# Order of the probability transposes against two projection pieces in a graph attention kernel

## The chip, the cores and the metric

The kernel runs on one core of one Trainium2 chip. The metric is the device time of one execution in microseconds (us). Before the change it is 728.45 us, the median of 3 runs (728.12 to 730.07).

The engines are TensorE (PE in the profile; PEld is its weight load), VectorE (DVE), ScalarE (ACT), GpSimd (POOL) and SyncE (SP). Each works through its own instructions in the order of its program, and they wait for one another by semaphores.

## The reference

There are 32 graphs of 256 nodes with 384 features. The layer is attention with six heads of 64 features, masked by an adjacency matrix, then a residual sum and a layer norm over the features:

```python
q = _heads(x @ Wq + bq); k = _heads(x @ Wk + bk); v = _heads(x @ Wv + bv)
scores = einsum('bhqd,bhkd->bhqk', q, k) / sqrt(64)
bias = where(adj, 0.0, -9e15)[:, None]
probs = softmax(scores + bias, axis=-1)
ctx = einsum('bhqk,bhkd->bhqd', probs, v)          # heads put side by side again
out = _layernorm(x + (ctx @ Wf + bf), axis=-1)
```

All is float32. The projections and the scores are taken from operands that are split into a high part and a low part, three products for one.

## The kernel before

The work is tiled in 16 pairs of graphs (512 tokens). A pair has six units, u = 0 to 5: unit u holds two heads (c = u // 2) of one graph of the pair (g = u % 2). All pairs are written out one behind the other; there is no loop on the chip.

One unit goes through all engines. PE computes the scores (`scores`, L700 to L718) into two score banks. VectorE adds the mask, takes the row minimum and writes to `probs` (`mask_scores`, L553 to L567). ScalarE takes the exponential of the four tiles of 128 x 256 and their row sums (`exps`, L434 to L441). VectorE inverts the sums (`invert_sums`, L569), once for all four tiles. GpSimd multiplies the four tiles (`scale_probs`, L362). PE transposes them, eight transposes of 128 x 128, four for each head; a head's four wait for the scaling of its two tiles (`turn_probs`, L720 to L730). ScalarE copies the two transposed banks to `probs_t` (`copy_turned`, L443 to L449). Later PE multiplies with v (`times_v`, L732), two units at a time, in units 1, 3 and 5.

Between these steps PE runs pieces of the projections of other pairs, by the table `WORK` (L93 to L100). A piece is named by its kind: "q", "k", "v" project tokens of the next pair, "o" is the output projection of the pair before last (or of the last), and "x" transposes the input of the pair after next. `WORK[u]` has three lists. In most units list 0 and list 1 have one piece each; unit 5 has two x pieces in list 0 and, in list 2, the third x piece and an o piece:

```python
([("q", 1, 2, 1)], [("k", 1, 2, 0)], [("v", 1, 3, 1)]),                        # unit 4
([("x", 2, 0, 0), ("x", 2, 1, 1)], [], [("x", 2, 2, 0), ("o", -1, 0, 1)]),     # unit 5
```

The last number of a piece is its bank, 0 or 1. A piece waits until the piece that had its bank before has been taken out (`make_next`, L800 to L805). Taking out (`take`) is ScalarE's high part (L464 to L481) and then VectorE's low part (L600 to L612) for x, q and k; ScalarE alone for v; VectorE alone for o. Pairs 14 and 15 have tables of their own with less work (L101 to L113), and pair 0 and pair 1 lack the o pieces of pairs that do not exist. The units 0 and 1 of pair 0 have been started ahead of the pairs.

The order around the change is written out by hand in `turn` of each engine. PE (L788 to L827) runs scores of u, list 0, transposes of unit u-1, list 1, `times_v`, list 2. ScalarE (L483 to L517) takes two or three exponentials of u, the takes of list 0, the other exponentials, the copies of unit u-1, the takes of list 1; in unit 5 exponentials and takes alternate and the copies stand before the last exponentials. VectorE (L637 to L660) masks u, takes list 0, inverts the sums of u, takes list 1, and so on. In unit 2 VectorE also computes moments of an earlier pair, and in unit 4 it normalises one. GpSimd (L395 to L410) scales u and, in units 0 and 1, builds the mask of the next pair, for which it waits for the adjacency data. SyncE (L290 to L323) stacks the q and k of the next pair by DMA; for this it waits for the low parts (L293) and for scores of the pair before (L294).

Of the kernel before, what the change touches and what calls it, by code (L numbers as in the profile page):

```python
# [67 lines left out]
def graph_attention(nc, x, adj, wq, bq, wk, bk, wv, bv, wf, bf, out):  # L68
# [8 lines left out]
    UNITS = 2 * C  # L77
# [60 lines left out]
    with ExitStack() as ctx:  # L138
# [289 lines left out]
        @block.scalar  # L428
        def _(act):
            def split_weight(n):  # L430
                act.wait_ge(w_loaded[n], 16)
                nc.scalar.copy(w_high[:, n], w_raw[n]).then_inc(w_high_ready, 1)  # L432

            def exps(i, u, tiles=range(TILES)):  # L434

                for k in tiles:
                    at = u * TILES + k
                    act.wait_ge(masked, i.count(UNITS * TILES, at + 1))
                    tile = probs[:, u % 2, k]
                    nc.scalar.activation(tile, tile, ACT.Exp, bias=low_col[:, at:at + 1], scale=-1.0,  # L440
                                         accum_out=sum_col[:, at:at + 1]).then_inc(exp_done, 1)  # L441

            def copy_turned(i, u):  # L443


                wait(act, pv_done, i.count(UNITS, u - 3))
                for h in range(2):
                    act.wait_ge(p_turned, i.count(2 * UNITS, 2 * u + h + 1))
                    nc.scalar.copy(probs_t[:, turned_slot(i, u), h], turned_bank[h][:]).then_inc(pt_ready, 1)  # L449

            def context_high(i, c):
                act.wait_ge(pv_done, i.count(UNITS, 2 * c + 2))
                nc.scalar.activation(ctx_high[:, i.par, c], ctx_bank[:], ACT.Identity,  # L453
                                     bias=bv_col[:, c:c + 1]).then_inc(ctx_high_ready, 1)

            def last_context_high(g):

                part = slice(g * S, (g + 1) * S)
                last = Pair(0, PAIRS - 1)
                act.wait_ge(pv_done, last.count(UNITS, 2 * C - 1 + g))  # L460
                nc.scalar.activation(ctx_high[:, last.par, C - 1, part], last_ctx_bank[g][:, part], ACT.Identity,
                                     bias=bv_col[:, C - 1:C]).then_inc(ctx_high_ready, 1)

            def take(kind, j, n, bank):  # L464
                if kind == "x":
                    act.wait_ge(x_turned, j.count(C, n + 1))
                    nc.scalar.copy(xt_high[:, n], proj_bank[bank][:]).then_inc(xt_high_ready, 1)
                elif kind in "qk":
                    act.wait_ge(qk_done, j.count(2 * C, 2 * n + "qk".index(kind) + 1))
                    if kind == "q":  # L470

                        if n < 2:
                            wait(act, stacked[n + 1], stack_count(j.plus(-1)))
                        else:
                            act.wait_ge(stacked[0], stack_count(j))
                    part, column = (0, bq_col) if kind == "q" else (2, bk_col)
                    nc.scalar.activation(qk_flat[:, flat_slot(j, n), part], proj_bank[bank][:], ACT.Identity,  # L477
                                         bias=column[:, n:n + 1]).then_inc(qk_high_ready, 1)
                elif kind == "v":
                    act.wait_ge(v_done, j.count(T, n + 1))  # L480
                    nc.scalar.copy(v_sb[:, j.par, n], proj_bank[bank][:, 0:D]).then_inc(v_ready, 1)  # L481

            def turn(i):  # L483
                follows = not isinstance(i.m, int) or i.off >= 1

                def take_all(u, at):
                    for piece in work(i, u, at):
                        take(*piece)

                for u in range(UNITS):  # L490
                    begun = not follows and u < 2
                    if u == 5:
                        exps(i, u, (0,))
                        for piece, tile in zip(work(i, u, 0), (1, 2)):
                            take(*piece)
                            exps(i, u, (tile,))
                        rest = range(1 + len(list(work(i, u, 0))), TILES)
                        copy_turned(i, u - 1)
                        exps(i, u, rest)
                    else:  # L500
                        split = 3 if u % 2 == 0 else 2
                        if not begun:
                            exps(i, u, range(split))
                        take_all(u, 0)
                        if not begun:
                            exps(i, u, range(split, TILES))
                        if u:
                            if u != 1 or follows:
                                copy_turned(i, u - 1)
                        elif follows:  # L510
                            copy_turned(i.plus(-1), UNITS - 1)
                        take_all(u, 1)
                    if u == 1 and follows:
                        context_high(i.plus(-1), C - 1)
                    if u in (3, 5):
                        context_high(i, u // 2 - 1)
                    take_all(u, 2)  # L517

            act.dma_start(w_raw[WQ], weights[WQ]).then_inc(w_loaded[WQ], 16)
            take("x", Pair(0, 0), *FIRST[0][2:])  # L520
            split_weight(WQ)
            for kind, j, n, bank in FIRST[1:3]:
                take(kind, Pair(0, j), n, bank)
            split_weight(WK)

            act.wait_ge(bias_loaded, 64)
            for kind, j, n, bank in FIRST[3:5]:
                take(kind, Pair(0, j), n, bank)
            split_weight(WV)
            for kind, j, n, bank in FIRST[5:11]:  # L530
                take(kind, Pair(0, j), n, bank)
            first = Pair(0, 0)
            exps(first, 0)
            for kind, j, n, bank in FIRST[11:13]:
                take(kind, Pair(0, j), n, bank)
            split_weight(WF)
            for kind, j, n, bank in FIRST[13:]:
                take(kind, Pair(0, j), n, bank)
            copy_turned(first, 0)
            exps(first, 1)  # L540
            turns(act, turn)
            copy_turned(Pair(0, PAIRS - 1), UNITS - 1)
            for g in range(2):
                last_context_high(g)
# [145 lines left out]
        def _(pe):  # L690
# [97 lines left out]
            def turn(i):  # L788
                peeled = isinstance(i.m, int)

                if peeled and i.off == PAIRS - 1:
                    held = {0: ("k", i, 2), 1: ("o", i.plus(-2), 0)}
                elif not peeled or i.off >= 2:
                    held = {0: ("x", i.plus(1), 2), 1: ("o", i.plus(-2), 0)}
                elif i.off == 1:
                    held = {0: ("x", Pair(0, 2), 2), 1: ("x", Pair(0, 2), 1)}
                else:
                    held = {0: ("x", Pair(0, 1), 2), 1: ("x", Pair(0, 1), 1)}

                def make_next(pieces):  # L800
                    for kind, j, n, bank in pieces:

                        pe.wait_ge(*emptied(*held[bank]))
                        make(kind, j, n, bank)
                        held[bank] = (kind, j, n)  # L805

                if peeled and i.off == 1:

                    pe.wait_ge(w_ready[WF], 1)
                for u in range(UNITS):  # L810
                    begun = peeled and i.off == 0 and u < 2
                    if not begun:
                        scores(i, u)
                    make_next(work(i, u, 0))
                    if u:
                        if not begun:
                            turn_probs(i, u - 1)
                    elif not peeled or i.off >= 1:
                        turn_probs(i.plus(-1), UNITS - 1)
                    make_next(work(i, u, 1))  # L820
                    if u in (3, 5):
                        times_v(i, u - 3)
                        times_v(i, u - 2)
                    elif u == 1 and (not peeled or i.off >= 1):
                        times_v(i.plus(-1), UNITS - 2)
                        times_v(i.plus(-1), UNITS - 1)
                    make_next(work(i, u, 2))  # L827
# [79 lines left out]
```

## Time and profile before

| | |
|---|---|
| median of 3 runs | 728.45 us (728.12 to 730.07) |
| the profiled execution | 729.37 us |
| its span in the profile | 727.6 us |
| mean granted clock of TensorE | 0.993 |
| PE busy | 703.4 us, 97% of the span |
| PEld, DVE, ACT, POOL busy | 84%, 54%, 61%, 40% |

The time of an execution is a little longer than the span that the profile covers. The busy time of PE says that it nearly always has a matmul under way; the chain of work that ended last and the time lines say whether it waits. In a time line a row gives start and length in us, the engine, the line and operation, what it writes and reads, and how many alike follow one another (x8); in brackets stands how long the engine had been idle and which engine's work ended that.

### The profile page before, as it was taken

To read this page: it belongs to the slowest core of one execution; us is meant where nothing else is said; L and a number is where in the kernel's file an instruction comes from. 1 tells how busy PE (TensorE), PEld (TensorE's weight loads), DVE (VectorE), ACT (ScalarE), POOL (GpSimd) and SP (SyncE) were. 2 spreads that over 40 slices of the span, in tenths; PEclk is the share of its full clock that TensorE was granted. 3 is DMA by queue.
4 is the path that set the end of the run, shared out by engine and by line. 5 is a ranking of instruction groups with operands and counts; after the bars stand their busy time and mean duration, and the time that the engine had idled before them with its cause. 6 is when DMAs were issued, how large, how long until landed. Compare 5 with 4: busy or idle time off the path is not lost.

```text
span 727.6 us, 13262 instructions
## 1 busy us (share of the span) xinstructions
PE 703.4 (97%) x4512; PEld 610.6 (84%) x4512; DVE 389.6 (54%) x1316; ACT 445.5 (61%) x1222; POOL 290.4 (40%) x522
## 2 busy tenths in 40 slices
PE   5879999999999999999999999999999999999995
PEld 4768788888888888889888888888888888888884
DVE  3243445565554664556465555655555465546576
ACT  3445776666665757566665656656566575656661
POOL 1222334343534434343443533435253434434662
PEclk9989999999999999999999999999999999999999
DMA  7784775767477656757766576666747766666402
GB/s 234 174 212 100 171 185 138 166 176 188 121 188 176 183 135 168 184 131 190 172 171 176 141 186 160 181 147 175 189 106 202 174 164 171 152 140 151 131 33 99
DMA packets 66515, 117.20 MB, mean 161 GB/s; under 512 B 16656, under 2 KB 41872, under 8 KB 66448
## 3 DMA queue, kind: packets, MB, share of 16 engines
q1 hardware_dynamic: 66048, 115.77, 63.3%
q8 instruction: 36, 0.59, 0.3%
q10 hardware_dynamic: 400, 0.59, 0.2%
q14 instruction: 31, 0.25, 0.1%
HBM read 28.25 MB, written 12.58 MB: 56 GB/s over the span
## 4 chain that ended last, share of the span: by engine, by line
PE 91%; ACT 3%; DVE 2%; DMA 2%; SPq 1%; POOL 1%; issue 1%; POOLq 0%; DVEq 0%
PE proj_bank L697 51%; PE score_bank L715 12%; PE ctx_bank L745 12%; PE turned_bank L728 11%; PE proj_bank L757 3%; ACT probs L440 1%; DMA x_raw<-in_x_dram 1%; PE turned_bank L697 1%; DMA adj_raw<-in_adj_dram 1%; DVE stats L626 1%; PE score_bank L855 0%; POOL probs L368 0%; ACT w_high L432 0%; SPq L300 0%; POOL w_low L373 0%
## 5 line engine op out<-in xcount | busy, mean ns | idle before, releaser
L368 POOL TENSOR_SCALAR probs<-probs,inv_col 128x256 f32<-128x256 f32 x384 | 183.7, 498 | 380.6 <-DVE inv_col L572 380.4
L440 ACT ACTIVATE probs<-probs,low_col 128x256 f32<-128x256 f32 x384 | 192.3, 502 | 123.3 <-DVE low_col L564 123.3
L564 DVE CUSTOM_DVE_ANT_0 probs<-score_bank,mask 128x256 f32<-128x256 f32 x384 | 139.4, 420 | 36.0 <-PE score_bank L715 36.0
L715 PEld LDWEIGHTS score_bank<-qk_stack 128*128 128x128 f32 x768 | 101.3, 189 | 12.4 <-issue 12.1
L715 PE MATMUL score_bank<-qk_stack 128*128 128x256 f32 x768 | 110.4, 286 | 0.0
L449 ACT COPY probs_t<-turned_bank 128x512 f32<-128x512 f32 x192 | 101.4, 578 | 5.1 <-PE turned_bank L728 5.1
L728 PE MATMUL turned_bank<-ident,probs 128*128 128x128 f32 x768 | 101.7, 276 | 2.6 <-POOL probs L368 2.5
L728 PEld LDWEIGHTS turned_bank<-ident,probs 128*128 128x128 f32 x768 | 90.4, 142 | 10.5 <-POOL probs L368 3.7
L745 PE MATMUL ctx_bank<-probs_t,v_sb 128*64 128x256 f32 x760 | 92.6, 385 | 0.0
L697 PE MATMUL proj_bank<-xt_high,w_high 128*128 128x512 f32 x276 | 84.5, 415 | 2.9 <-DVE xt_low L603 1.2
L576 DVE SCALAR_TENSOR_TENSOR ctx_low<-ctx_bank,bv_col,ctx_high 128x512 fp32r<-128x512 f32 x47 | 35.3, 751 | 88.1 <-ACT ctx_high L453 88.1
L697 PE MATMUL proj_bank<-xt_low,w_high 128*128 128x512 f32 x276 | 78.7, 394 | 0.0
L697 PE MATMUL proj_bank<-xt_high,w_low 128*128 128x512 f32 x276 | 78.1, 391 | 0.0
L745 PEld LDWEIGHTS ctx_bank<-probs_t,v_sb 128*64 128x64 f32 x760 | 50.3, 136 | 30.9 <-issue 10.4
L440 ACT ACTIVATION_READ_ACCUMULATOR probs<-probs,low_col 128x1 f32 x384 | 72.3, 188 | 0.0
L609 DVE SCALAR_TENSOR_TENSOR qk_flat<-proj_bank,bq_col,qk_flat 128x512 fp32r<-128x512 f32 x46 | 34.5, 751 | 60.7 <-ACT qk_flat L477 60.7
L453 ACT ACTIVATE ctx_high<-ctx_bank,bv_col 128x512 fp32r<-128x512 f32 x47 | 32.4, 689 | 54.4 <-PE ctx_bank L745 54.4
L697 PE MATMUL proj_bank<-w_high,xt_high 128*128 128x384 f32 x186 | 63.9, 344 | 0.0
L697 PE MATMUL proj_bank<-w_high,ctx_high 128*128 128x384 f32 x180 | 63.1, 351 | 0.0
L697 PEld LDWEIGHTS proj_bank<-xt_low,w_high 128*128 128x128 f32 x276 | 52.5, 190 | 12.2
L697 PE MATMUL proj_bank<-w_high,xt_low 128*128 128x384 f32 x186 | 62.7, 337 | 0.0
L697 PE MATMUL proj_bank<-w_low,xt_high 128*128 128x384 f32 x186 | 62.4, 336 | 0.0
(100 smaller groups left out, 992.3 us busy)
## 6 DMA issues: line engine op xcount, KB each, us to landing
qk_stack<-qk_flat SPq DMA_DIRECT2D x96, 384.0 KB, 4.0
qk_stack<-qk_flat SPq DMA_DIRECT2D x288, 128.0 KB, 3.8
x_raw<-in_x_dram SPq DMA_DIRECT2D x16, 768.0 KB, 5.1
out_dram<-y_sb SPq DMA_DIRECT2D x15, 768.0 KB, 3.6
resid<-in_x_dram SPq DMA_DIRECT2D x14, 768.0 KB, 5.1
adj_raw<-in_adj_dram SPq DMA_DIRECT2D x16, 128.0 KB, 4.9
out_dram<-y_sb SPq DMA_DIRECT2D x4, 192.0 KB, 2.0
y_sb<-in_L_gnn_Wq_dram ACTq DMA_DIRECT2D x1, 576.0 KB, 6.3
```

The costliest lines, as they stand in the source:

```text
L368: nc.gpsimd.tensor_scalar(tile, tile, inv_col[:, at:at + 1], 1.0, ALU.mult, ALU.mult).then_inc(scaled, 1)
L440: nc.scalar.activation(tile, tile, ACT.Exp, bias=low_col[:, at:at + 1], scale=-1.0, accum_out=sum_col[:, at:at + 1]).then_inc(exp_done, 1)
L449: nc.scalar.copy(probs_t[:, turned_slot(i, u), h], turned_bank[h][:]).then_inc(pt_ready, 1)
L453: nc.scalar.activation(ctx_high[:, i.par, c], ctx_bank[:], ACT.Identity, bias=bv_col[:, c:c + 1]).then_inc(ctx_high_ready, 1)
L564: nc.vector.tensor_tensor_reduce(out=probs[:, u % 2, k], in0=score_bank[(2 * u + h) % 3][:, q * S:(q + 1) * S], in1=mask[:, i.par, (u % 2) ...
L576: nc.vector.scalar_tensor_tensor(out=ctx_low[:, i.par, c], in0=ctx_bank[:], scalar=bv_col[:, c:c + 1], in1=ctx_high[:, i.par, c].bitcast(F ...
L609: nc.vector.scalar_tensor_tensor(out=qk_flat[:, slot, low], in0=proj_bank[bank][:], scalar=column[:, n:n + 1], in1=qk_flat[:, slot, high]. ...
L697: last = nc.tensor.matmul(bank_ap, stationary, moving, start=(n == 0), stop=(n == len(terms) - 1))
L715: mm = nc.tensor.matmul(banks[h][:, q * S:(q + 1) * S], qk_stack[:, c, h, 0, rows], qk_stack[:, c, h, part, keys], start=part == 1, stop=p ...
L728: mm = nc.tensor.transpose(turned_bank[h][:, at:at + P], probs[:, u % 2, h * QT + q, k * P:(k + 1) * P], ident[:])
L745: mm = nc.tensor.matmul(bank[d, g * S:(g + 1) * S], v_sb[:, i.par, g * QT + k, feats], probs_t[:, turned_slot(i, u), h, k * S:(k + 1) * S] ...
L757: mm = nc.tensor.transpose(full[:, t * P:(t + 1) * P], x_raw[:, j.par, t, tokens], ident[:])
```

## The change

PE runs the transposes of unit u-1 directly behind the scores of u, and list 0 and list 1 of the pieces behind them. ScalarE copies the transposed banks of unit u-1 before the exponentials of unit u. Nothing else is moved, and the instructions are the same.

```diff
@@ ScalarE: turn
                 for u in range(UNITS):
                     begun = not follows and u < 2
+                    if u:
+                        if u != 1 or follows:
+                            copy_turned(i, u - 1)
+                    elif follows:
+                        copy_turned(i.plus(-1), UNITS - 1)
                     if u == 5:
                         exps(i, u, (0,))
                         for piece, tile in zip(work(i, u, 0), (1, 2)):
                             take(*piece)
                             exps(i, u, (tile,))
                         rest = range(1 + len(list(work(i, u, 0))), TILES)
-                        copy_turned(i, u - 1)
                         exps(i, u, rest)
                     else:
                         split = 3 if u % 2 == 0 else 2
...
                         if not begun:
                             exps(i, u, range(split, TILES))
-                        if u:
-                            if u != 1 or follows:
-                                copy_turned(i, u - 1)
-                        elif follows:
-                            copy_turned(i.plus(-1), UNITS - 1)
                         take_all(u, 1)
@@ PE: turn
                     if not begun:
                         scores(i, u)
-                    make_next(work(i, u, 0))
                     if u:
                         if not begun:
                             turn_probs(i, u - 1)
                     elif not peeled or i.off >= 1:
                         turn_probs(i.plus(-1), UNITS - 1)
+                    make_next(work(i, u, 0))
                     make_next(work(i, u, 1))
```

## Rows read from the trace of the kernel before

**Rows 1.** The page's part 4, the chain that ended last, by engine:
```profile
PE 91%; ACT 3%; DVE 2%; DMA 2%; SPq 1%; POOL 1%; issue 1%; POOLq 0%; DVEq 0%
```

**Rows 2.** Busy time by stretch: length, busy PE, PEld, DVE, ACT, POOL, clock, DMA:
```profile
40.00:58.00 18.00, 14.84 (x67) 12.29 (x66) 6.45 (x23) 9.04 (x24) 4.94 (x10) 0.87 0.86 210
...
72.50:89.00 16.50, 15.27 (x113) 12.27 (x111) 8.82 (x33) 11.74 (x34) 4.31 (x9) 1.00 0.68 166
...
335.00:378.40 43.40, 43.40 (x284) 37.83 (x283) 24.11 (x83) 27.45 (x76) 17.91 (x33) 1.00 0.66 167
```

**Rows 3.** Time line of PE, unit 5 of a pair inside the loop:
```profile
328.40 1.11 PE L715 MATMUL score_bank<-qk_stack 128*128 128x256 f32 x8
329.35 1.03 PE L757 MATMUL proj_bank<-ident,x_raw 128*128 128x128 f32 x8
330.22 1.04 PE L728 MATMUL turned_bank<-ident,probs 128*128 128x128 f32 x8
...
333.48 0.42 PE L697 MATMUL proj_bank<-w_high,ctx_high 128*128 128x384 f32 x1
```

**Rows 4.** Time lines of PE and ScalarE, the last transposes and their copies:
```profile
711.95 1.23 PE L728 MATMUL turned_bank<-ident,probs 128*128 128x128 f32 x8
...
712.64 1.17 ACT L449 COPY probs_t<-turned_bank 128x512 f32<-128x512 f32 x2 [1.75 <-PE turned_bank L728]
```

**Rows 5.** Time lines of ScalarE, VectorE and GpSimd in the unit 5 of rows 3:
```profile
331.36 0.57 ACT L467 CAST xt_high<-proj_bank 128x512 fp32r<-128x512 f32 x1
...
332.33 1.06 ACT L449 COPY probs_t<-turned_bank 128x512 f32<-128x512 f32 x2
333.27 0.53 ACT L440 ACTIVATE probs<-probs,low_col 128x256 f32<-128x256 f32 x1
...
331.96 0.69 DVE L603 TENSOR_TENSOR xt_low<-proj_bank,xt_high 128x512 fp32r<-128x512 f32 x1 [0.28 <-ACT xt_high L467]
...
334.20 1.85 POOL L368 TENSOR_SCALAR probs<-probs,inv_col 128x256 f32<-128x256 f32 x4 [4.10 <-DVE inv_col L572]
```

**Rows 6.** The chain in order of time (start, length): one q piece behind scores:
```profile
119.10 2.08 PE proj_bank L697 x9
```

**Rows 7.** Time lines of GpSimd and PE in pair 0, unit 2:
```profile
50.09 0.62 POOL L359 TENSOR_SCALAR mask<-adj_raw 128x512 f32<-128x512 uint8 x1 [16.49 <-DMA adj_raw<-in_adj_dram]
...
51.79 2.03 PE L728 MATMUL turned_bank<-ident,probs 128*128 128x128 f32 x8 [2.54 <-POOL probs L368]
```

**Rows 8.** Time line of PE: scores in pairs 1, 14 and 15; the last row transposes:
```profile
85.17 1.12 PE L715 MATMUL score_bank<-qk_stack 128*128 128x256 f32 x8
...
88.96 1.21 PE L715 MATMUL score_bank<-qk_stack 128*128 128x256 f32 x8
...
661.30 1.11 PE L715 MATMUL score_bank<-qk_stack 128*128 128x256 f32 x8
...
666.66 1.21 PE L715 MATMUL score_bank<-qk_stack 128*128 128x256 f32 x8
...
672.71 1.12 PE L715 MATMUL score_bank<-qk_stack 128*128 128x256 f32 x8
...
678.23 1.12 PE L715 MATMUL score_bank<-qk_stack 128*128 128x256 f32 x8
...
683.22 1.12 PE L715 MATMUL score_bank<-qk_stack 128*128 128x256 f32 x8
...
690.16 1.21 PE L715 MATMUL score_bank<-qk_stack 128*128 128x256 f32 x8
...
695.23 1.12 PE L715 MATMUL score_bank<-qk_stack 128*128 128x256 f32 x8
...
700.60 1.21 PE L715 MATMUL score_bank<-qk_stack 128*128 128x256 f32 x8
...
704.00 1.20 PE L715 MATMUL score_bank<-qk_stack 128*128 128x256 f32 x8
...
706.61 1.34 PE L728 MATMUL turned_bank<-ident,probs 128*128 128x128 f32 x8
```

## The prediction

> **What bounds the kernel now.** Read the chain of the work that ended last first: TensorE (PE) holds nine tenths of it [rows 1]. Then the busy time of each engine by stretch. From 335 to 378.4 us, one pair of the loop, PE is busy for all 43.40 us at full clock [rows 2]. Its idle time lies in the first 89 us (for example 18.00 - 14.84 and 16.50 - 15.27 us in the two stretches shown) and in the tail. So inside the loop nothing is to be gained by starting work earlier; a reordering can only add waits, or leave things as they are. What has to be found is the slack of each wait that the change tightens. For that I read the time lines of PE and of the engines that feed it.
>
> **What the change does to the chains.** I call scores S, transposes T. In unit u, PE ran S(u), first piece, T(u-1), second piece. Now it runs S(u), T(u-1), first piece, second piece. No instruction is added or removed. ScalarE now waits for T(u-1) and copies it before the exponentials of u; it works in order, so behind this wait stand all exponentials of u, the takes of the pieces, and through them VectorE's low halves and reciprocal, and GpSimd's scaling. The moved steps issue no DMA. SyncE's stacking waits for scores of a running pair besides the low halves (L293 and L294), and is used a pair later; I cost it at nothing; were that cover gone, every microsecond of lateness would show in the next pair.
>
> Two things follow. T(u-1) loses the first piece as time in which scaling could finish. And a closed loop appears: T(u-1), copies, exponentials of u, reciprocal, scaling of u, T(u).
>
> **The loop, step by step.** In unit 5, S to the next step is 329.35 - 328.40 = 0.95 us [rows 3]; so T starts at S+0.95. A T that is awaited shows how soon a copy can follow: 711.95 to 712.64, 0.69 us [rows 4]; the next ScalarE instruction behind two copies starts 0.94 after them (332.33 to 333.27) [rows 5]. So exponentials start at S+0.95+0.69+0.94 = S+2.6. The last of four starts 3 x 0.5 later; the scaling 0.93 behind that (333.27 to 334.20) [rows 5], so at S+5.0. It takes 1.85 for four tiles [rows 5]; T's first half needs two tiles (S+6.0), its second half all four (S+6.9). Unhindered, the second half is due four transposes after T's start, 0.4 (eight of x take 330.22 - 329.35 = 0.87 [rows 3]), so at S+length+1.35. Thus a unit shorter than about 5.55 us makes the next T wait. Units with a q piece among the exponentials scale later, at about S+5.8: T ends at S+1.75, the piece takes 2.08 [rows 6], plus some 0.3 until it is seen, plus its activation, priced as the cast of the same size (0.57), plus one exponential. In the loop they hold a third piece besides, and about 1 us is left.
>
> **Inside the loop: unit 5.** Here eight x transposes go from before T to behind it, and the piece o follows, which needs bank 1 empty, that is the second x tile's low half. Before: cast of it at 331.36, low half 331.96 to 332.65, PE's o at 333.48: 0.8 us spare [rows 3, 5]. Now: T at 329.35, copies from 330.04, exponentials from 330.98, then exponential, cast, exponential (0.97 for one such couple, 331.36 to 332.33, plus 0.5), so the second cast starts at 332.45, not 331.36 [rows 5]. Its low half ends 1.29 later (331.36 to 332.65), at 333.74, and PE can go on just behind that, 0.3 us later than 333.48. The exponentials themselves end only 0.1 later, since the copies were among them already. The price is 0.32 us in each of 13 pairs (those that have both x and o): 4.2. Bounds: 0 if the copy follows T by less than I took, 0.5 (6.5 in all) if the semaphores cost some 0.05 more at each of four steps. I take the rows' value. The other five units come out with 0.3 us or more to spare on every bank; I cost them at nothing.
>
> **The start.** In pair 0 the mask of pair 1 waits for adjacency data until 50.09, the scaling of unit 1 stands behind it on GpSimd, and T(1) starts at 51.79 whatever is done elsewhere [rows 7]. The piece q filled part of this wait, PE idled 2.54 us nonetheless. Now q comes behind T: a piece of 2.08 [rows 6] no longer hidden, +2.1. In pair 1 unit 1 has no piece and lasts 88.96 - 85.17 = 3.79 [rows 8]; the next T's second half is due at 3.79+1.35 = 5.1 and ready at 6.9, a wait of 1.8 that q (2.08) covered before. In unit 0 of this pair PE waited 1.2 us (16.50 - 15.27 in that stretch [rows 2]) with q for x; T now runs in that wait but waits itself, so I give back only 0.2. Together +1.6 (bounds 1.2 and 2.0).
>
> **The tail.** From pair 14 on the units are short. Lengths from the starts of S [rows 8]: 5.36, 6.05, 5.52, then in pair 15 4.99, 6.94, 5.07, 5.37, 3.40. By the loop: T in unit 4 of pair 14 waits 0.5 (length 5.36, its v take delays scaling to S+5.4); unit 5, behind a unit whose q is then late and whose scaling runs beside the normalisation, 0.7; in pair 15, T(0) behind 4.99 us waits 0.5, T(2) behind 5.07 us with a v take 0.9, and T(4) behind only 3.40 us 2.65, of which the old order paid some 0.4 (T from 706.61 lasts 1.34 instead of 1.04 [rows 3, 8]); 0.2 of that comes back, since T(5), 1.23 long [rows 4], no longer waits. Sum 0.5+0.7+0.5+0.9+2.0 = 4.6, bounds 3.6 and 5.6.
>
> **Sum.** Against the profiled execution's 729.37 us (span 727.6): 2.1+1.6+4.2+4.6 = 12.5, so 741.9. The median of the runs lies 0.9 lower, so 741.0 there. Bounds together: 2.0+1.2+0+3.6 = 6.8 and 2.2+2.0+6.5+5.6 = 16.3, that is 735 to 745.
>
> **Rivals.** First, the loop hides unit 5: PE goes on without the 0.3, only start and tail pay, 2.1+1.6+4.6 = 8.3, so 736.7. For it: the margin is of the size of what I read off; against: every one of four durations comes from a row.
>
> Second, the clock. PE idle for 2.54 us before 51.79 came back at half speed: eight transposes took 2.03 instead of 1.04, and the stretch's granted clock is 0.87, between the levels 1.2 and 2.4 GHz [rows 2, 3, 7]. An idle time of 1.23 us (16.50 - 15.27) left the clock at 1.00 [rows 2]. The new waits before T(4) in pair 15 (about 1.8) and in pair 1 lie between. If the clock fell at both, each costs between 1.0 (T alone) and 18 x 0.13 = 2.3: about +3, 744. The Trainium skill (TensorE: Matmul & The Clock Gate, "Why this matters for your kernels") tells to avoid idle gaps between bursts of matmuls, since they return the clock to its lower level; the rows agree for 2.54 us, and nothing here shows it at 1.8.
>
> Third, the loop binds everywhere: if each pass took about 1.3 us more than I add up, all units would wait some 0.3, 84 units of the 14 full pairs, +25, 767. Against: five units have about 1 us left.
>
> Fourth, not slower: both pieces now run as one block of matmuls. If the switch from transposes to a piece behind S costs less than the old switch between two pieces, PE saves at each of 96 units. It decides from 12.5/96 = 0.13 us per unit, giving 729. For it: the first instructions behind T are slower than later ones. Against: one switch per unit remains, only a different piece pays it; and S directly followed by another kind costs 0.95 now [rows 3], a piece 2.08 behind S [rows 6].
>
> That the change doesn't do what it says would be to find T behind the pieces still; PE works in program order, so I give that nothing.
>
> **Chances.** Forecast 0.60, first rival 0.20, clock 0.10, loop everywhere 0.05, not slower 0.05 (0.02 faster, 0.03 within 0.3%, about what a measurement can tell from none). All others are slower by over 0.3% (2.2 us): 0.95. The range takes in the forecast's bounds, the first rival and the clock: 734 to 746.
>
> **What would show it.** PE idle before T(1) of pair 0 of over 5 us instead of 2.54; idle before T in pair 1's unit 2 and in the last pair, released by GpSimd's scaling; in loop pairs a wait of 0.3 us before the piece o of unit 5, released by VectorE's xt_low; ScalarE's longest wait no longer for VectorE's minima but for T. A loop pair of 43.4 us still would make step "unit 5" wrong; PE idle elsewhere in the loop would make my slack wrong; a total below 733 would say that PE packs better in the new order.

## The result and the profile after

The changed kernel takes 743.17 us (median of 4 runs, 741.92 to 743.44) where the kernel before takes 728.33 (4 runs, 728.12 to 730.07). The ratio is 1.0191 with a 95% interval of 1.0174 to 1.0208: it is slower, by 1.7 to 2.1%. The profiled execution took 741.92 us, its span is 740.1 us and its mean granted clock 0.991. The forecast was 741.0, within 734 to 746.

Part 4 of the profile's page of the changed kernel, the chain that ended last by engine, answers to [rows 1]:

```profile
PE 81%; ACT 9%; DVE 3%; POOL 2%; DMA 2%; SPq 1%; issue 1%; POOLq 0%; DVEq 0%; ACTq 0%
```

PE's share falls from 91 to 81%, ScalarE's rises from 3 to 9%: ScalarE's copies and exponentials now lie on the path. In the view of who waited for whom (us in total, times, longest) four lines tell how:

```profile
ACT probs_t L449 <- PE turned_bank L727: 137.9, 106, 7.0
...
PE turned_bank L727 <- POOL probs L368: 11.4, 13, 5.6
...
PEld proj_bank L696 <- DVE xt_low L602: 5.2, 15, 0.4
...
ACT probs L440 <- DVE low_col L563: 0.9, 1, 0.9
```

ScalarE waits for transposes 106 times and hardly ever for the masked scores; most of that costs nothing. What costs is that PE waits for GpSimd's scaling 13 times, and that its weight loads wait for the low half of x 15 times, at most 0.4 us. Unit 5 of the pair of [rows 3] and [rows 5] in the time line after:

```profile
333.14 1.11 PE L714 MATMUL score_bank<-qk_stack 128*128 128x256 f32 x8
...
334.09 1.03 PE L727 MATMUL turned_bank<-ident,probs 128*128 128x128 f32 x8
...
334.78 1.07 ACT L449 COPY probs_t<-turned_bank 128x512 f32<-128x512 f32 x2 [0.96 <-PE turned_bank L727]
...
335.74 0.52 ACT L440 ACTIVATE probs<-probs,low_col 128x256 f32<-128x256 f32 x1
...
337.21 0.59 ACT L467 CAST xt_high<-proj_bank 128x512 fp32r<-128x512 f32 x1
...
337.83 0.69 DVE L602 TENSOR_TENSOR xt_low<-proj_bank,xt_high 128x512 fp32r<-128x512 f32 x1 [0.28 <-ACT xt_high L467]
...
338.58 0.19 PEld L696 LDWEIGHTS proj_bank<-w_high,ctx_high 128*128 128x128 f32 x1 [0.35 <-DVE xt_low L602]
```

T starts 0.95 behind S, the copies 0.69 behind T, the exponentials 0.96 behind the copies, and the second cast of x 1.47 behind the first exponential. Its low half ends at 338.52 and the piece o starts at 338.58. Between the starts of scores the unit now lasts 7.11 us (333.14 to 340.25), before 6.74 (328.40 to 335.14).

At the start, the time lines of GpSimd and PE that answer to [rows 7]:

```profile
49.17 0.62 POOL L359 TENSOR_SCALAR mask<-adj_raw 128x512 f32<-128x512 uint8 x1 [16.70 <-DMA adj_raw<-in_adj_dram]
...
50.86 2.02 PE L727 MATMUL turned_bank<-ident,probs 128*128 128x128 f32 x8 [5.60 <-POOL probs L368]
```

PE's idle time before T(1) is 5.60 instead of 2.54 us: q and the 0.62 us that q itself waited for its bank no longer lie in it, and PE was done with the scores of unit 2 some 1.0 us earlier in this execution (they start at 44.15, before at 45.19). That T(1) begins 0.9 us earlier than before is the adjacency data: the mask starts at 49.17 instead of 50.09, and T(1) 1.69 and 1.70 us behind it.

PE's time line in pair 1 and in pairs 14 and 15, only the transposes that had to wait; four are one head's half:

```profile
80.69 0.66 PE L727 MATMUL turned_bank<-ident,probs 128*128 128x128 f32 x4 [0.66 <-POOL probs L368]
81.60 0.66 PE L727 MATMUL turned_bank<-ident,probs 128*128 128x128 f32 x4 [0.25 <-POOL probs L368]
...
87.92 0.66 PE L727 MATMUL turned_bank<-ident,probs 128*128 128x128 f32 x4 [0.15 <-POOL probs L368]
...
92.46 0.66 PE L727 MATMUL turned_bank<-ident,probs 128*128 128x128 f32 x4 [0.86 <-POOL probs L368]
93.36 0.65 PE L727 MATMUL turned_bank<-ident,probs 128*128 128x128 f32 x4 [0.25 <-POOL probs L368]
...
676.25 0.65 PE L727 MATMUL turned_bank<-ident,probs 128*128 128x128 f32 x4 [0.25 <-POOL probs L368]
...
683.00 0.66 PE L727 MATMUL turned_bank<-ident,probs 128*128 128x128 f32 x4 [0.45 <-POOL probs L368]
...
694.03 0.66 PE L727 MATMUL turned_bank<-ident,probs 128*128 128x128 f32 x4 [0.25 <-POOL probs L368]
...
706.11 0.66 PE L727 MATMUL turned_bank<-ident,probs 128*128 128x128 f32 x4 [0.27 <-POOL probs L368]
707.01 0.66 PE L727 MATMUL turned_bank<-ident,probs 128*128 128x128 f32 x4 [0.25 <-POOL probs L368]
...
717.37 0.66 PE L727 MATMUL turned_bank<-ident,probs 128*128 128x128 f32 x4 [1.68 <-POOL probs L368]
718.47 0.66 PE L727 MATMUL turned_bank<-ident,probs 128*128 128x128 f32 x4 [0.44 <-POOL probs L368]
```

The starts of the 96 scores of both traces, one beside the other, say where the time went. Counted from the start of T(1), which the adjacency data set in both, the lag grows like this:

| stretch | forecast, us | traces, us |
|---|---|---|
| pair 0, T(1) to S(3): 59.22 - 50.86 against 57.94 - 51.79 | 2.1 | 2.2 |
| pair 1, up to its S(3): -0.03 before its S(0), then -0.20, 0.38 and 1.48 in units 0 to 2 | 1.6 | 1.6 |
| up to S(0) of pair 14: unit 5 of pairs 1 to 13, 0.37 to 0.39 each | 4.2 | 4.8 |
| pairs 14 and 15 to the end: 0.47, 0.75, 0.60, 0.97, 0.11 up to S(5), then 1.98 | 4.6 | 4.9 |
| all, counted from T(1) | 12.5 | 13.5 |

### The profile page after: what moved, and what is told of

It reads as the page before. It is cut to its first block, busy times and chain, and to the rows that moved or that the text cites. A ratio compares the mean times of both kernels' runs of the same rounds, so it can differ in the third digit from the quotient of the medians.

```text
span 740.1 us, 13262 instructions
## 1 busy us (share of the span) xinstructions
PE 707.6 (96%) x4512; PEld 613.0 (83%) x4512; DVE 390.4 (53%) x1316; ACT 445.1 (60%) x1222; POOL 289.1 (39%) x522
## 4 chain that ended last, share of the span: by engine, by line
PE 81%; ACT 9%; DVE 3%; POOL 2%; DMA 2%; SPq 1%; issue 1%; POOLq 0%; DVEq 0%; ACTq 0%
PE proj_bank L696 49%; PE score_bank L714 12%; PE turned_bank L727 10%; PE ctx_bank L744 8%; ACT probs L440 4%; ACT probs_t L449 3%; POOL probs L368 2%; ACT xt_high L467 2%; DVE xt_low L602 1%; DMA x_raw<-in_x_dram 1%; PE turned_bank L696 1%; DMA adj_raw<-in_adj_dram 1%; PE score_bank L854 0%; ACT w_high L432 0%; DVE qk_flat L608 0%
## 5 line engine op out<-in xcount | busy, mean ns | idle before, releaser
L449 ACT COPY probs_t<-turned_bank 128x512 f32<-128x512 f32 x192 | 104.2, 589 | 137.9 <-PE turned_bank L727 137.9
L727 PE MATMUL turned_bank<-ident,probs 128*128 128x128 f32 x768 | 103.5, 277 | 11.4 <-POOL probs L368 11.4
L727 PEld LDWEIGHTS turned_bank<-ident,probs 128*128 128x128 f32 x768 | 87.3, 142 | 14.7 <-POOL probs L368 14.5
L440 ACT ACTIVATION_READ_ACCUMULATOR probs<-probs,low_col 128x1 f32 x384 | 75.1, 196 | 0.0
```

What stands on the lines that cost most here:

```text
L727: mm = nc.tensor.transpose(turned_bank[h][:, at:at + P], probs[:, u % 2, h * QT + q, k * P:(k + 1) * P], ident[:])
```

## The experiments

Each was timed beside the kernel before in the same series; its median there lay between 729.1 and 729.9 us, so the ratios are what to compare. All together:

| kernel | median, us | ratio to before (95% interval) |
|---|---|---|
| changed | 743.17 | 1.0191 (1.0174 to 1.0208) |
| e1: x taken first in unit 5 | 739.42 | 1.0134 (1.0115 to 1.0153) |
| e2: x taken later in unit 5 | 749.22 | 1.0264 (1.0244 to 1.0284) |
| e3: PE's half alone | 737.96 | 1.0110 (1.0093 to 1.0127) |
| e4: ScalarE's half alone | 839.10 | 1.1498 (1.1481 to 1.1515) |
| e5: pairs 2 to 13 alone | 734.51 | 1.0060 (1.0043 to 1.0076) |
| e6: e5, x taken first | 729.90 | 1.0003 (0.9994 to 1.0012) |
| e7: changed, masks later | 738.42 | 1.0124 (1.0106 to 1.0142) |
| e8: before, masks later | 724.68 | 0.9925 (0.9909 to 0.9942) |
| e9: pairs 0 and 1 alone | 734.83 | 1.0067 (1.0050 to 1.0084) |
| e10: pairs 14 and 15 alone | 736.41 | 1.0093 (1.0077 to 1.0110) |
| e11: changed, last unit as before | 741.94 | 1.0173 (1.0159 to 1.0187) |
| e12: changed once more | 743.77 | 1.0191 (1.0176 to 1.0205) |

**Unit 5: a wait, or the new order of matmuls?** e1 and e2 leave PE's program as changed and move only ScalarE's takes of x.

```diff
@@ e1, ScalarE, unit 5
-                        exps(i, u, (0,))
-                        for piece, tile in zip(work(i, u, 0), (1, 2)):
...
-                        exps(i, u, rest)
+                        take_all(u, 0)
+                        exps(i, u)
```

> The changed kernel, but in unit 5 ScalarE takes both x pieces right behind the copies and does all four exponentials after them. Theory (the piece o of unit 5 waits for the low half of the second x tile, 0.37 us in 13 pairs): that low half comes about 1 us earlier, the wait goes, 743.2 - 4.8 = 738.4 us. Rival (the new order of matmuls itself costs 0.37 us per pair on PE): stays at 743.

```diff
@@ e2, ScalarE, unit 5
-                        exps(i, u, (0,))
-                        for piece, tile in zip(work(i, u, 0), (1, 2)):
+                        exps(i, u, (0, 1))
+                        for piece, tile in zip(work(i, u, 0), (2, 3)):
...
-                        rest = range(1 + len(list(work(i, u, 0))), TILES)
+                        rest = range(2 + len(list(work(i, u, 0))), TILES)
```

> The changed kernel, but in unit 5 one exponential more stands before each x take (two exponentials, take, exponential, take, exponential). Theory: the second x take is later by one exponential, about 0.5 us, and all of it is seen on PE in 13 pairs: 743.2 + 6.5 = 749.7 us. Rival (PE's own order): stays at 743.

By the ratios e1 gives back 0.57% of 729 us, 4.2 us, and e2 costs 0.73%, 5.3 us more. In e1's trace the lag no longer grows from pair 2 to 13; in e2's it grows 0.87 us in each unit 5, 0.50 more than the changed kernel's 0.37. PE's time line of e2, third x piece and o piece of one unit 5:

```profile
341.89 0.66 PE L756 MATMUL proj_bank<-ident,x_raw 128*128 128x128 f32 x4 [0.22 <-DVE xt_low L602]
342.86 0.44 PE L696 MATMUL proj_bank<-w_high,ctx_high 128*128 128x384 f32 x1 [0.32 <-DVE xt_low L602]
```

Both pieces now wait, each for the low half that has to leave its bank. The cost follows the time of the take, so it is the wait, and PE's new order by itself is free.

**The two halves alone.**

```diff
@@ e3, PE (ScalarE as before)
-                    make_next(work(i, u, 0))
                     if u:
                         if not begun:
                             turn_probs(i, u - 1)
...
+                    make_next(work(i, u, 0))
                     make_next(work(i, u, 1))
```

> Only PE's half of the change; ScalarE keeps the order of before (copies behind the exponentials). Theory: no wait in unit 5; the exponentials no longer wait for transposes, so scaling is some 0.9 us earlier and the waits of short units shrink: start 2.1 + 1.0, tail about 2.2, so 728.3 + 5.3 = 733.6 us (731.5 to 735.5). Rival (the transposes' place on PE is the whole cost): 743.

```diff
@@ e4, ScalarE as in the change (PE as before)
                     begun = not follows and u < 2
+                    if u:
+                        if u != 1 or follows:
+                            copy_turned(i, u - 1)
+                    elif follows:
+                        copy_turned(i.plus(-1), UNITS - 1)
...
-                        copy_turned(i, u - 1)
```

> Only ScalarE's half of the change; PE keeps the order of before (first piece, then transposes). Theory: the exponentials wait for transposes that are 2 us later, q is taken behind them, and the third piece of units 0, 2 and 4 waits 1.6 us for q's bank, o in unit 5 1.2 us: 6 us in each of 13 to 14 pairs, about 805 us (780 to 825). Rival (ScalarE's order is harmless in the loop, the closed loop having slack): 730 to 745.

e3 is between the two theories: no wait in unit 5, but 8.0 us over before (1.1% of 730) instead of 5.3. Its trace puts 2.7 us in pair 0 (counted from T(1)), 1.2 in pair 1, some 0.9 in all the pairs of the loop, and 3.6 in the last two pairs; I had put 2.2 there. That is 7.5 us at the ends, where the changed kernel's trace has 8.7. So ScalarE's order is not what makes the ends slow: placing T before the first piece does most of it, as the piece was cover. e4 went the way of the theory and beyond its range, 109 us over before (839.10 - 729.89). Two lines, of its view of waits and of its time line of PE:

```profile
PE proj_bank L696 <- DVE qk_flat L608: 65.2, 43, 1.6
```

```profile
423.50 0.44 PE L696 MATMUL proj_bank<-w_high,xt_high 128*128 128x384 f32 x1 [1.57 <-DVE qk_flat L608]
```

The third pieces of units 0, 2 and 4 wait 1.57 us for q's bank, as worked out (1.6), but the starts of scores fall back 1.82 us for each. The idle time of a row counts from the end of a matmul that, running free, the next would have overlapped; the loss between starts is larger by that overlap (0.16 us here) and by a slower restart (0.28 us from this matmul to the next, where 0.17 is usual). With three units at 1.82, unit 5 at 1.46 and 0.31 in unit 3, a pair loses 7.2 us, not 6.0. Together the halves cost less than ScalarE's half alone, because PE's half brings the transposes forward that ScalarE now waits for.

**Where in the kernel.** The same edits on PE and ScalarE under a condition on the pair, with the old order elsewhere:

```diff
@@ e5, PE; ScalarE alike (e9: i.off < 2; e10: i.off >= PAIRS - 2)
+                    inner = 2 <= i.off < PAIRS - 2
+                    if not inner:
+                        make_next(work(i, u, 0))
-                    make_next(work(i, u, 0))
                     if u:
...
+                    if inner:
+                        make_next(work(i, u, 0))
```

> The change in pairs 2 to 13 alone; pairs 0, 1, 14 and 15 keep the order of before on PE and on ScalarE. Theory: only the wait of unit 5 is left, 12 x 0.37 = 4.5, so 728.3 + 4.5 = 732.8 us. Rival (the ends' loss is made in the loop, as lateness that they show): stays near 743.

```diff
@@ e6, ScalarE, on e5
+                    if u == 5 and inner:
+                        take_all(u, 0)
+                        exps(i, u)
-                    if u == 5:
+                    elif u == 5:
```

> The change in pairs 2 to 13 alone, and in their unit 5 ScalarE takes both x pieces right behind the copies. Theory: nothing is left of the loss and nothing is gained, 728.3 us within 0.7. Rival (the new order packs PE's matmuls better, hidden so far by the wait): below 727.

> The change in pairs 0 and 1 alone. Theory: the uncovered q piece of pair 0 (2.3), the waits of pair 1 (1.7) and its unit 5 (0.4): 4.4 us over the kernel before, 732.7 where that is 728.3. Rival (lateness at the start is made good later, as the loop has slack): under 1 us.

> The change in pairs 14 and 15 alone. Theory: the waits for GpSimd's scaling in short units, 0.5, 0.7, 0.6, 1.0 and 2.0 us: 4.8 us over the kernel before, 733.1 where that is 728.3. Rival (the tail is lost only because the loop arrives late): under 1 us.

e5 costs 0.60%, 4.4 us, and its lag grows by 0.37 to 0.39 in unit 5 of each of 12 pairs. e6 is e5 with e1's edit in it: 1.0003, no difference that can be measured, and in the trace PE is busy for all of the stretch of [rows 2]:

```profile
335.00:378.40 43.40, 43.40 (x283) 38.05 (x282) 23.96 (x83) 27.30 (x77) 17.85 (x32) 1.00 0.67 167
```

So inside the loop the change neither packs PE better nor worse, and the rival that has two pieces run together at a saving falls. e9 costs 0.67%, 4.9 us, a little over the 4.4 expected; its trace loses 3.3 us in pair 0 where the changed kernel's loses 2.2, which is the clock (below). e10 costs 0.93%, 6.8 us, 2.0 over what was expected; its waits have the lengths of the changed kernel's, and in its trace 1.6 us of the rest is the clock (below).

**What sets the start.** GpSimd's order in pair 0 alone:

```diff
@@ e7 on the changed kernel, e8 on the kernel before, GpSimd
                     scale_probs(i, u)
-                    if u < 2 and not ends:
+                    if u < 2 and not ends and i.off:
                         build_mask(i.plus(1), u)
+                    if u == 1 and i.off == 0:
+                        build_mask(i.plus(1), 0)
+                        build_mask(i.plus(1), 1)
```

> The changed kernel, but GpSimd builds both masks of pair 1 behind the scaling of unit 1 of pair 0, not one before it. Theory (the first transposes wait for scaling that stands behind a mask that waits for adjacency data): they start some 3 us earlier, and the stop is short enough for the clock: 743.2 - 5 = 738 us (736.5 to 740). Rival (they wait for the exponentials' chain): stays at 743.

> The kernel before, with GpSimd's masks of pair 1 both behind the scaling of unit 1 of pair 0. Theory: PE's 2.5 us of waiting for the first scaling go, and the transposes and the piece behind them keep full clock, 0.9 + 0.7 more: 728.3 - 4.2 = 724 us (723 to 726). Rival (the next wait takes their place): 727 to 728.3.

Both came out as the theory has it: e7 lies at 1.0124 against the changed kernel's 1.0191, 4.9 us, and e8 is 0.75% faster than the kernel before, 5.5 us by the ratio (4.0 between the two traced spans) for 4.2 expected: it beats both. GpSimd's time line of e8, and its T(1) in that of PE:

```profile
47.38 1.85 POOL L368 TENSOR_SCALAR probs<-probs,inv_col 128x256 f32<-128x256 f32 x4 [13.52 <-DVE inv_col L575]
49.98 1.21 POOL L359 TENSOR_SCALAR mask<-adj_raw 128x512 f32<-128x512 uint8 x2 [0.74 <-DMA adj_raw<-in_adj_dram]
51.29 1.86 POOL L368 TENSOR_SCALAR probs<-probs,inv_col 128x256 f32<-128x256 f32 x4
```

```profile
49.44 1.04 PE L731 MATMUL turned_bank<-ident,probs 128*128 128x128 f32 x8
```

The scaling is done before the adjacency data come, the masks are still ready over 20 us before pair 1 reads them, and PE's transposes follow q without a wait and at full clock (eight in 1.04 us, before in 2.03).

**The last long wait, and the spread.** Two more runs:

```diff
@@ e11, PE and ScalarE (old order in unit 5 of the last pair alone)
+                    inner = not (i.off == PAIRS - 1 and u == 5)
```

> The changed kernel, but unit 5 of the last pair keeps the order of before on PE and ScalarE (piece o ahead of the awaited transposes). Theory: the o piece fills most of PE's last long wait, 1.6 us less; and with that wait shorter the clock does not fall there, which in some traces of these experiments costs 1.5 us more: between 1.6 and 3.1 us below the changed kernel, about 740.5, and its runs lie closer together. Rival (the clock falls for another reason): 1.6 us below, with the same spread.

> The changed kernel once more, beside the run above. Theory: 742 to 744 us; whether the second half of the last pair's awaited transposes runs at half speed (1.12 instead of 0.66 us for four) differs from execution to execution, and the time with it by 1.5 us. Rival (the clock always stays up in this kernel): runs within 0.5 us of each other, apart from what the start varies.

e11 is 1.8 us below e12 by the medians, and in its trace the part behind the last scores is 1.4 us shorter: the o piece was cover there. But its runs (740.82 to 742.83) lie as far apart as those of e12 (741.89 to 744.19), and e12's trace shows no fall of the clock at the end. The mean granted clock is 0.991 in all eight runs of this kernel, and 0.989 in all of e1, whose trace has that fall. So, as far as these runs show, the clock is not what spreads this kernel's runs; the rival holds for that part. Between the two traced executions the adjacency data make the difference: the mask starts at 49.17 and 51.19, T(1) at 50.86 and 52.88, and the spans are 740.1 and 742.0 us. The other executions have no trace.

```profile
51.19 0.62 POOL L359 TENSOR_SCALAR mask<-adj_raw 128x512 f32<-128x512 uint8 x1 [17.07 <-DMA adj_raw<-in_adj_dram]
```

## Why the prediction held, and where it did not

**The bound.** That PE has no idle time in the loop to give back held: e6 changes the order in 12 pairs and the time stays.

**The closed loop** from T over the copies, exponentials and scaling to the next T held with its numbers: T at S+0.95, copies 0.69 behind, exponentials 0.96 behind these (0.94 was taken). The five other units show no wait in the loop; the rival in which the loop binds everywhere did not come.

**Unit 5** was the step most in doubt. It came, in 13 pairs, at 0.37 instead of 0.32 us, as two of the steps are 0.02 us longer each (0.96 for 0.94, and 1.31 for 1.29 from the second cast to the end of its low half) and PE's restart behind the wait is 0.03 slower (0.28 for 0.25 from the first matmul of o to the second). e1 and e2 show that it is the bank of the second x piece.

**The start** came at 2.2 and 1.6 us for 2.1 and 1.6. In pair 1 the sum is better than its terms: the wait of T(1) was put at 1.8 and cost 1.48, and T(0) in unit 1 lost 0.38 us that the sum does not have. In unit 0 T waited itself, q came behind it, and GpSimd's scaling of unit 0 ran from 86.02 to 87.86, when T(0) had already started at 87.16. e7 and e8 show that the adjacency data hold T(1); that q was only cover follows from T(1)'s idle time, 5.60 for 2.54.

**The tail** came at 4.9 for 4.6, wait by wait: 0.47, 0.75, 0.60, 0.97 and 2.1 for 0.5, 0.7, 0.5, 0.9 and 2.0. For T(4) the prediction takes 2.65 us where its own loop gives 6.9 - 3.40 - 1.35 = 2.15, and does not say why. The trace has the half microsecond: the second half starts at S+7.4 (718.47 - 711.05), as the scaling of unit 4, which runs while VectorE normalises, takes 2.26 us instead of 1.85.

**The total.** Counted from T(1) the trace lost 13.5 us for 12.5, of which 0.6 is unit 5. That the profiled execution's 741.92 us meets its forecast of 741.9 is luck: the adjacency data came 0.9 us earlier than in the trace before and hid what the sum lacked. The median lies 2.2 us above its forecast; what the sum lacked is 1.0 of that, and the rest is traced to no step. T(1) starts 2.0 us apart in the two traces of the changed kernel.

**The clock** was the rival that I kept apart. In the changed kernel's two traces it did not fall behind the new waits, in pair 1 or in the last pair; in e1, e7 and e10 it did, in the last pair, at 1.4 to 1.6 us. Splitting the cost between the halves failed more: in e3's expectation the tail without ScalarE's half was put at 2.2 and measured 3.6, since I credited ScalarE's earlier exponentials in full. In pair 14 e3 loses 0.47 and 0.75 us, as much as the changed kernel: there the takes of v and q, whose pieces come behind T in both, stand among the exponentials (in unit 4 ScalarE idles 0.69 us for q before the last of them).

## What to carry to other kernels

Where the bounding engine has no idle time, list what a reordering takes from each wait as cover, unit by unit, and look at the shortest units and at the ends first. A step that moves ahead on one engine needs everything in front of it ready earlier; if the engine that must deliver works in order and now waits for the moved step too, a loop is closed, and its length against the shortest unit tells where it binds. A prerequisite that waits for a transfer should not stand before work that does not need it (e8).

## What the runs showed of the hardware that was not expected

After idle times of 1.68 and 0.44 or 0.45 us in the last pair, the second four transposes took 0.65 or 0.66 us in three traces (changed, e12, e2) and 1.11 or 1.12 in three others (e1, e7, e10). Time lines and stretch of e10:

```profile
711.96 1.12 PE L737 MATMUL turned_bank<-ident,probs 128*128 128x128 f32 x4 [0.44 <-POOL probs L368]
```

```profile
710.90:714.00 3.10, 2.66 (x12) 2.42 (x13) 2.04 (x10) 1.47 (x3) 2.93 (x4) 0.66 0.47 176
```

The granted clock of 0.66 lies between the two levels, 1.2 and 2.4 GHz. Behind the last scores e10 then takes 1.6 us longer than the changed kernel (3.54 against 1.98 over the kernel before). At the start, an idle time of 1.73 us (e7) left both fours at 0.66; behind one of 2.08 to 2.21 us (e4, e5, e6) the first four took 0.66 to 0.72 us and the second four 1.08 to 1.12; behind one of 2.54 us [rows 7] all eight took 2.03. The Trainium skill (TensorE: Matmul & The Clock Gate, "Why this matters for your kernels") warns of idle gaps between bursts of matmuls, of longer ones than these. These traces agree that gaps bring the lower level, and shorter ones were enough here. In the last pair the same gaps ended either way; whether the kernel or the single execution decides is not shown, as the two traces of one kernel (changed and e12) agree.

How fast the clock comes back differs too. The 6 us behind T(1), as a stretch of the changed kernel and of e9 (the third number from the end is the granted clock):

```profile
50.86:56.86 6.00, 6.00 (x23) 5.00 (x24) 0.36 (x1) 3.73 (x11) 1.47 (x3) 0.70 0.59 128
```

```profile
52.51:58.51 6.00, 6.00 (x18) 4.94 (x19) 0.00 (x0) 2.75 (x9) 1.47 (x3) 0.50 0.49 106
```

At 0.50 PE was on the lower level throughout, and pair 0 took 1.1 us longer from T(1) to S(3) (61.94 - 52.51 = 9.43 for 8.36).
